# FP4 unpack in pairs of tiles at both ends of the attention stage, and row maxima as a 97th row of the score stacks

**Trace summary.** One profiled execution on the slowest core, in us unless ns is written; L12 is line 12 of the kernel. 1 busy time (PEld: TensorE's weight loads), 2 busy tenths in 40 slices (PEclk: granted clock), 3 DMA queues, 4 the chain that ended last, 5 costly groups with the idle time before them and its releaser, 6 DMA issues. The chain is left out here.

```text
span 845.0 us, 17637 instructions
## 1 busy us (share of the span) xinstructions
PE 753.4 (89%) x6062; PEld 427.4 (51%) x6062; DVE 638.3 (76%) x1114; ACT 449.3 (53%) x683; POOL 318.2 (38%) x346
## 2 busy tenths in 40 slices
PE   4699999999999999999998655988999899989997
PEld 4265555555655555555555332333455445545576
DVE  4458799889888988898868662998866887767641
ACT  3145666565656666666666424775444454444530
POOL 0334334333333333343333311796433433343421
PEclk9799999999999999999999766999999899999999
DMA  8400000000000000000000000000000100010011
GB/s 313 157 1 2 2 6 2 5 5 0 5 5 5 0 5 5 5 0 5 0 2 2 1 1 1 0 1 1 0 1 1 50 1 1 0 51 1 1 62 38
DMA packets 15944, 15.63 MB, mean 18 GB/s; under 512 B 9231, under 2 KB 9498, under 8 KB 15902
## 3 DMA queue, kind: packets, MB, share of 16 engines
q1 hardware_dynamic: 15902, 15.08, 5.5%
HBM read 10.88 MB, written 4.19 MB: 18 GB/s over the span
## 5 line engine op out<-in xcount | busy, mean ns | idle before, releaser
L1155 PE MATMUL bank<-w_high,v_gu 128*128 128x512 f16 x352 | 139.1, 395 | 17.7 <-DVE gate L1205 7.2
L1205 DVE SCALAR_TENSOR_TENSOR gate<-bank,s_gu,gate 128x512 f32<-128x512 f32 x132 | 97.9, 742 | 54.6 <-PE bank L1156 51.6
L1156 PE MATMUL bank<-w_low,v_gu 128*128 128x512 f16 x352 | 137.2, 390 | 0.0
L835 ACT ACTIVATE xprob<-bank 128x1024 f32<-128x1024 f32 x64 | 65.5, 1024 | 43.0 <-PE bank L404 43.0
L1305 POOL TENSOR_TENSOR up_last<-up,up_last 128x512 f32<-128x512 f32 x44 | 56.3, 1280 | 79.2 <-ACT up_last L1240 68.4
L674 DVE TENSOR_REDUCE xneg_max<-bank 128x8 f32<-128x1024 f32 x64 | 77.8, 1216 | 9.1 <-PE bank L394 9.1
L1155 PEld LDWEIGHTS bank<-w_high,v_gu 128*128 128x128 f16 x352 | 34.6, 98 | 98.8 <-issue 29.6
L1295 POOL TENSOR_TENSOR h<-gate,up_last 128x512 f32<-128x512 f32 x44 | 60.4, 1373 | 45.1 <-ACT gate L1245 44.3
L1240 ACT ACTIVATE up_last<-bank,s_gu 128x512 f32<-128x512 f32 x44 | 30.4, 690 | 88.1 <-PE bank L1156 88.1
L348 PE MATMUL bank<-w_high,z_high 128*128 128x512 f16 x192 | 74.9, 390 | 1.5 <-DVE z_low L710 1.5
L349 PE MATMUL bank<-w_low,z_high 128*128 128x512 f16 x192 | 74.2, 386 | 0.0
(11 more groups left out here) (151 smaller groups left out, 1742.5 us busy)
## 6 DMA issues: line engine op xcount, KB each, us to landing
out<-ctx_all SPq DMA_DIRECT2D x16, 256.0 KB, 2.1
x_all<-in_x SPq DMA_DIRECT2D x1, 3584.0 KB, 22.2
raw_w<-in_L_attn_Wqkv_w SPq DMA_DIRECT2D x3, 1024.0 KB, 10.3
bias<-in_L_attn_Wqkv_b SPq DMA_DIRECT2D x1, 768.0 KB, 14.5
words<-in_L_ffn_gate_up_packed SPq DMA_DIRECT2D x11, 64.0 KB, 2.0
x_all<-in_x SPq DMA_DIRECT2D x1, 512.0 KB, 13.3
words<-in_L_ffn_down_packed SPq DMA_DIRECT2D x11, 32.0 KB, 2.1
selectors<-in_consts SPq DMA_DIRECT2D x1, 320.0 KB, 2.9
```

The costliest lines, as they stand in the source:

```text
L835: nc.scalar.activation(xprob[:, j::4].rearrange("p u g q -> p u (g q)"), x01[:].rearrange("p (u n) -> p u n", u=2), ACT.Exp).then_inc(a4_a ...
L1155: nc.tensor.matmul(unit_bank(n, m)[:], values, z_high[:, n % 2, g, :], start=True, stop=False)
L1156: nc.tensor.matmul(unit_bank(n, m)[:], values, z_low[:, n % 2, g, :], start=False, stop=True).then_inc(t_pe.sem, 1)
L1205: nc.vector.scalar_tensor_tensor(acc[:, slot, :], unit_bank(n, m)[:], s_gu[:, w * IT:(w + 1) * IT, :][:, it, g:g + 1], acc[:, slot, :], AL ...
```

**Timings so far.**

| | before |
|---|---|
| median of 3 runs | 845.3 us (843.98 to 845.56) |
| the profiled execution | 846.78 us, span 845.0 us |
| PE busy | 753.4 us (89%) |
| DVE busy | 638.3 us (76%) |
| ACT busy | 449.3 us (53%) |
| POOL busy | 318.2 us (38%) |
| granted TensorE clock, mean | 0.96 |

**Task.**

```python
x = x + attn(layernorm(x), Wqkv, bqkv)            # 16 sequences x 128 tokens x 512, 16 heads of 32, rotary, causal
x = x + xattn(layernorm(x), ctx, ctx)             # 32 query heads of 16, 8 key/value heads, softmax over 128
# feed-forward: weights are FP4 codes, 8 to an int32, one f16 scale per row and 128 inputs
nib = w[:, :, None] >> (4 * arange(8)) & 15
w   = FP4_LUT[nib].reshape(out, in) * repeat(scales.T, 128, axis=1)
h   = silu(x @ w_gate.T) * (x @ w_up.T)           # 1408 hidden units = 11 tiles of 128
y   = h @ w_down.T
x = x + y / sqrt(mean(y * y) + 1e-6)
```

**Modification.**

- No turn of the loop unpacks. Turns 0, 1, 2, 15, 16 and 17 each unpack two tiles (the last one only one): the bit operations take two tiles' columns at once, the rest goes tile by tile. The words of the first pair are loaded in the first block.
- `dn_rows` is written with a stride and read in order, where it was written in order and read with a stride.
- The matmuls with the selector, the tables `max_cols` and `xmax_cols` and the multiplies that filled them are gone. The maxima are transposed as they are ([128, 16] and [128, 32], f32), copied to f16 rows by ACT, and a DMA on SP's queue moves the rows into one partition of the query stack (row 96 for self attention, rows 48 and 112 for cross), against a row of ones in the key stack.
- PE, DVE, ACT and POOL have a new order within the turn.
- `wd_low` in the feed-forward stage has a buffer of its own, where it was written over `w_down`.

```diff
+        words = sb("words", [P, 2, FP4_WORDS], I32)
...
+        def load_words(sp, i):
+            for w in range(tiles_of(i)):
+                sp.dma_start(words[:, w, 0:2 * D // 8].rearrange("p (w c) -> p w c", w=2), gu_tiles[2 * i + w]).then_inc(loaded["words"], 16)
+                sp.dma_start(words[:, w, 2 * D // 8:].rearrange("p (t c) -> p t c", t=KD), dn_tiles[2 * i + w]).then_inc(loaded["words"], 16)
...
-        q_stack = sb("q_stack", [3 * HD, NH, P], F16, tmp)
-        k_stack = sb("k_stack", [3 * HD, NH, P], F16, tmp)
+        q_stack = sb("q_stack", [3 * HD + 1, NH, P], F16, tmp)
+        k_stack = sb("k_stack", [3 * HD + 1, NH, P], F16, tmp)
         neg_max = sb("neg_max", [P, NH], F32, tmp)
-        max_cols = sb("max_cols", [P, 4, P], F16, tmp)
-        max_rows = sb("max_rows", [P, 4 * P], F16, tmp)
+        max_rows = sb("max_rows", [NH, P], F16, tmp)
...
+        xmax_rows = sb("xmax_rows", [2 * NH, P], F16, tmp)
...
+        BATCH_TURNS = (0, 1, 2, NB - 1, NB, NB + 1)
...
-        def in_loop(t):
-            return not isinstance(t, int)
+        def batch(t):
+
+            return BATCH_TURNS.index(t) if isinstance(t, int) and t in BATCH_TURNS else None
...
             def self_scores_t(j):
                 s = score[j % 2][:].rearrange("p (h q) -> p h q", h=4)
                 nc.tensor.matmul(s, ident16, bc(mask_kq, 1, 4), start=True, stop=False, skip_group_check=True)
-                nc.tensor.matmul(score[j % 2][:], sel_a[:, j, :], max_rows[:], start=False, stop=False, skip_group_check=True)
                 for i in range(4):
                     last = nc.tensor.matmul(s[:, i, :], k_stack[:, 4 * j + i, :], q_stack[:, 4 * j + i, :],
                                             start=False, stop=(i == 3), skip_group_check=True)
@@ -398,16 +420,8 @@
             def cross_scores_t(j):
                 for u, bank in ((0, x0), (1, x1)):
                     rows = slice(64 * u, 64 * (u + 1))
-                    nc.tensor.matmul(bank[:], sel_a[rows, j, :], xmax_rows[rows, :], start=True, stop=False)
-                for u, bank in ((0, x0), (1, x1)):
-                    rows = slice(64 * u, 64 * (u + 1))
-                    last = nc.tensor.matmul(bank[:], xk_stack[rows, j, :], xq_stack[rows, j, :, :], start=False, stop=True)
+                    last = nc.tensor.matmul(bank[:], xk_stack[rows, j, :], xq_stack[rows, j, :, :], start=True, stop=True)
                 last.then_inc(a4_pe.sem, 1)
-
-            def maxima(cols, bank16, steps):
-                for i in range(4):
-                    last = nc.tensor.transpose(bank16[:, i * P:(i + 1) * P], cols[:, i], ident16)
-                last.then_inc(steps.sem, 1)
...
+            def gate_up_transposes(w):
+                i = batch(t)
+                pe.wait_ge(*u_dve.after(i, "code3"))
+                pe.wait_ge(*(u_act.after(i, "gu0") if w else t1_free(t)))
+                for n in range(2 * KD):
+                    last = nc.tensor.transpose(t1_16[:, n * P:(n + 1) * P], code[:, w, n].rearrange("p k l -> p (k l)").bitcast(F16), ident16)
+                last.then_inc(u_pe.sem, 1)
...
             zs = extra_z(t)
+            if exists(d):
+                pe.wait_ge(*a3_dve.after(d, "m3"))
+                pe.wait_ge(*(unpacked(t - 1, "gu") if batch(t - 1) is not None else a3_act.after(d, "ks")))
+                nc.tensor.transpose(t1[0:2 * NH, 0:P], xneg_max[:], ident).then_inc(a4_pe.sem, 1)
...
+                pe.wait_ge(*shift_rows.after(d, "cross1"))
+                pe.wait_ge(*a3_dve.after(d, "m3"))
                 cross_scores_t(0)
...
+                nc.tensor.transpose(t0[0:NH, 0:P], neg_max[:], ident).then_inc(a2_pe.sem, 1)
...
+            if has_tile(t, 0):
+                gate_up_transposes(0)
...
+                pe.wait_ge(*shift_row.after(a, "self"))
+                pe.wait_ge(*a2_dve.after(a, "m2"))
+                self_scores_t(0)
...
+            if has_tile(t, 1):
+                gate_up_transposes(1)
+            project(2, q0, (2,))
+            if has_tile(t, 1):
+                down_transposes(1)
...
             def unpack(k):
-                i = t - FIRST
+                i = batch(t)
+                n = tiles_of(i)
                 if k == 0:
-                    dve.wait_ge(loaded["words"], (i + 1) * WORDS)
+                    dve.wait_ge(loaded["words"], i * WORDS + n * WORDS // 2)
                 else:
                     dve.wait_ge(*u_dve.after(i, f"code{k - 1}"))
-                half_words = words[:].bitcast(U16)
+                half_words = words[:, 0:n].bitcast(U16)
                 left = 9 - 4 * k
                 shift = ALU.logical_shift_left if left >= 0 else ALU.logical_shift_right
-                nc.vector.tensor_scalar(magnitude[:], half_words, abs(left), 0x0E00, shift, ALU.bitwise_and).then_inc(u_dve.sem, 1)
-                nc.vector.tensor_scalar(sign[:], half_words, 12 - 4 * k, 0x8000, ALU.logical_shift_left, ALU.bitwise_and).then_inc(u_dve.sem, 1)
+                nc.vector.tensor_scalar(magnitude[:, 0:n], half_words, abs(left), 0x0E00, shift, ALU.bitwise_and).then_inc(u_dve.sem, 1)
+                nc.vector.tensor_scalar(sign[:, 0:n], half_words, 12 - 4 * k, 0x8000, ALU.logical_shift_left, ALU.bitwise_and).then_inc(u_dve.sem, 1)
                 if k == 0:
-                    dve.wait_ge(*u_pe.after(i - 1, "gu"))
+                    dve.wait_ge(*u_pe.after(i - 1, "gu1"))
                 dve.wait_ge(*u_dve.after(i, f"sign{k}"))
-                nc.vector.tensor_tensor(code[:, :, k, :], magnitude[:].rearrange("p (n l) -> p n l", l=P // 4),
-                                        sign[:].rearrange("p (n l) -> p n l", l=P // 4), ALU.bitwise_or).then_inc(u_dve.sem, 1)
-
-            def down_rows():
-                i = t - FIRST
+                nc.vector.tensor_tensor(code[:, 0:n].rearrange("p w n k l -> p (w n) k l")[:, :, k, :],
+                                        magnitude[:, 0:n].rearrange("p w (n l) -> p (w n) l", l=P // 4),
+                                        sign[:, 0:n].rearrange("p w (n l) -> p (w n) l", l=P // 4), ALU.bitwise_or).then_inc(u_dve.sem, 1)
+
+            def down_rows(w):
+                i = batch(t)
                 dve.wait_ge(*u_dve.after(i, "code3"))
+                dve.wait_ge(*(u_pe.after(i - 1, f"down{w}")))
                 for n in range(KD):
-                    last = nc.vector.tensor_scalar(dn_rows[:, n, :].rearrange("p (l k) -> p l k", k=4), dn_code[:, n].bitcast(F16),
-                                                   s_dn[:, i, n:n + 1], FP4_UNIT, ALU.mult, ALU.mult)
+                    last = nc.vector.tensor_scalar(dn_rows[:, w, n, :].rearrange("p (l k) -> p k l", k=4), code[:, w, 2 * KD + n].bitcast(F16),
+                                                   s_dn[:, 2 * i + w, n:n + 1], FP4_UNIT, ALU.mult, ALU.mult)
                 last.then_inc(u_dve.sem, 1)
...
+            if batch(t) is not None:
+                unpack(0)
...
-            if in_loop(t):
-                unpack(0)
-            if exists(a):
-                q_copy(1, t1_16)
-                self_max(0)
-            if in_loop(t):
-                unpack(1)
-            if exists(a):
-                self_max(1)
-            if in_loop(t):
-                unpack(2)
...
-            if in_loop(t):
-                unpack(3)
...
+            if has_tile(t, 0):
+                down_rows(0)
...
-                dve.wait_ge(*a4_pe.after(c - 1, "max"))
-                dve.wait_ge(*a3_dve.after(c, "m3"))
-                nc.vector.tensor_tensor(xmax_cols[:, :, :, 0:NH], bc(xneg_max[:].rearrange("p (u h) -> p u h", u=2), 1, 4),
-                                        bc(delta_a, 2, 2), ALU.mult).then_inc(a3_dve.sem, 1)
...
+                act.wait_ge(*shift_rows.after(d - 1, "cross1"))
+                act.wait_ge(*a4_pe.after(d, "max"))
+                nc.scalar.copy(xmax_rows[:], t1[0:2 * NH, 0:P]).then_inc(a4_act.sem, 1)
...
+        def sp_turn(sp, t):
+            a, d = t - 1, t - 3
+            if exists(d):
+                sp.wait_ge(*a4_act.after(d, "max"))
+                sp.wait_ge(*a3_pe.after(d, "s3"))
+                for u in range(2):
+                    sp.dma_start(xq_stack[64 * u + 3 * XD:64 * u + 3 * XD + 1, :, :, :].rearrange("o j g q -> o (j g) q"),
+                                 xmax_rows[NH * u:NH * (u + 1), :]).then_inc(shift_rows.sem, 16)
+            if exists(a):
+                sp.wait_ge(*a2_act.after(a, "max"))
+                sp.dma_start(q_stack[3 * HD:3 * HD + 1, :, :], max_rows[:]).then_inc(shift_row.sem, 16)
+            if batch(t) is not None and batch(t) + 1 < len(BATCH_TURNS):
+                sp.wait_ge(*u_dve.after(batch(t), "sign3"))
+                load_words(sp, batch(t) + 1)
...
+                nc.vector.memset(k_stack[3 * HD:3 * HD + 1, :, :], 1.0).then_inc(pads_zeroed, 1)
...
+                nc.gpsimd.memset(xk16[:, :, 3, 0:1], 1.0).then_inc(pads_zeroed, 1)
...
```

(191 more changed lines are left out.)

231 lines of the change are left out of this document (74 added, 157 removed).

**Effect.** New time over old: 0.9747, so faster.

The changed kernel took 824.17 us (median of 4 runs, 823.3 to 826.25) beside 845.43 us for the kernel before on the same chip: a ratio of 0.9747, 95% interval 0.9731 to 0.9764. The profiled execution took 824.46 us and has a span of 822.7 us.

The account below looks back on a forecast made before the run. The prediction took PE to set the pace in the middle of the attention stage. Its terms, -42 us in the loop, -3 in turns 3 and 18 and +22 at the ends, gave -23 us: 822 us, between 808 and 838.

Parts of the forecast that it names:

- 42 us in the loop: Attention loop: each of eleven turns loses 1.8 us of unpack and 2.0 us of maxima work, together 42 us.
- 22 us at the ends: End turns of attention: five and a half unpack batches put back 20 to 30 us, less some 5; the sum used 22.
- The removed matmuls: Every full attention turn: four self selector matmuls and four cross pairs go, each 0.22 us of PE issue.
- The unpack out of the loop: Attention loop: a tile's unpack costs only about 1.8 us a turn, most of its vector work being hidden behind PE.
- short chain of the maxima: Full attention turns: the widening multiply with its 0.54 us wait and 0.2 us of transposes go; about 2.0 us with the matmuls.
- some of the wait coming back: Full attention turns: part of the saved wait returns as the wait for the small DMA; no size given.
- a little over half was hidden: End turns: a batch costs DVE 8 to 9 us, 12 with slow scaling; about half is hidden.
- the forecast 5: End turns: they too lose some 5 us of PE work, taken off the 20 to 30 us put back.
- the reason for the slow scalings: Unpack on DVE: scalings took 817 ns, reading with a stride of 32 elements; read in order, 0.2 to 0.4 us.
- The strongest counter-case: Scalings stay at 0.8 us, six end turns stretch 12 us each, DMA late every turn: about 853 us; any slowdown had chance 0.10.

**Why the prediction was right, and which of its steps was wrong.**

The main cause of the gain is the PE (TensorE) time of the removed selector matmuls, the ones that added the negated maxima to the transposed scores. With that time put back into the changed kernel it took 850.64 us instead of 824.17 us: 26.5 us, more than the whole gain of 21.3 us. Most of it shows in the loop turn of the attention stage, where PE sets the pace: 28.57 us before, 24.66 us after, 42.4 us in eleven turns. The six end turns that now unpack, with the new order there, gave back 21.6 us. The forecast of 822 us (808 to 838) met 824.17 us, and both of its large terms, 42 us in the loop and 22 us at the ends, were measured as 42.4 and 21.6 us. Their reasons were only partly right, and that they came out so close is in part luck.

Four kernels in the new order do not delay `z1_low` (the low halves of the normed inputs, which PE waits for) in the loop. They share out 2.64 of the 3.91 us of a loop turn; the rest is what separates them from the kernel before (loop turns in us):

| new order | selector matmuls' PE time kept | without it |
|---|---|---|
| unpack in the loop, behind `z1_low` | 27.30 | 25.58 |
| unpack at the ends | 26.38 | 24.66 |

- **The removed matmuls: 1.72 us, as forecast.** The prediction took 1.76 us from eight issues of 0.22 us. With that PE time put back into the changed kernel the loop turn rose to 26.38 us; with the unpack in the loop it made the same 1.72 us, and the kernel took 841.38 instead of 814.13 us. That is the largest part.
- **The unpack out of the loop: 0.92 us, not 1.8.** The prediction read 1.8 us from the 28.57 us of a loop turn against the 26.80 us of turn 15, which had no unpack, in the old order. In the new order the same move is worth 0.92 us, in both columns, so this term was sized at twice its worth. Two neighbouring turns do not give the price of an item: in the kernel with the unpack in the loop behind `z1_low` a loop turn with unpack took 25.48 us and turn 15 without it 25.74 us.
- **The new order and the short chain of the maxima: 1.27 us.** The prediction added the matmuls, a wait of 0.54 us and 0.2 us of transposes and took off an unstated part for the DMA, 2.0 us in all, which leaves about 0.24 us beside the matmuls. The kernel before took 28.57 us, and the new order with the unpack in the loop and the matmuls' PE time kept 27.30 us. PE's recorded waits fell by as much: 10.3 us in seven turns before (1.5 us a turn), 1.1 us in seven turns there (0.2 us). The two errors, 0.9 us too much for the unpack and 1.0 us too little here, nearly cancelled. How the 1.27 us divide between the order and the shorter chain was not tried.
- **The order is also what lets the maxima pay in the loop.** Changed alone, in the old order, they brought the loop turn to 28.04 us only and the kernel to 842.42 us: PE then waited 1.2 us a turn for the cross rows' DMA and 0.3 us for the self rows'. In the new order the self rows have the projections and a cross block ahead of them, the cross rows' transposes stand at the very start of the turn, and the loop shows no wait for a DMA. The prediction's "some of the wait coming back" is true of the old order and of the ends: in turns 16 to 18 PE of the changed kernel waits three times for the cross rows, 6.7 us in total.
- **The ends cost what was forecast, for a smaller return than was thought.** The prediction's words for the unpack, 20 to 30 us less 5 us of PE work, give 15 to 25 us, and its sum used 22. Against the kernel before, turns 0 to 2 and 15 to 18 grew by 21.6 us, in three parts that the profiled executions show. The unpack made 20.4 us: the kernel with the unpack in the loop behind `z1_low` has those turns 9.7, 5.2 and 5.5 us shorter (turns 0 to 2, turn 15, turns 16 to 18). DVE's busy time in them is 45 us higher in the changed kernel, so a little over half was hidden, as forecast. The lost matmuls gave 6.3 us back there, near the forecast 5. The new order with the rows by DMA took 7.6 us, 6.0 of them in turns 16 to 18 (81.16 against 75.18 us, both without unpack and with the matmuls' PE time). That last cost had no term in the prediction. It is why, with that PE time kept and the unpack in the loop, the new order made the kernel only 4.7 us faster (841.38 against 846.07 us on the same chip).
- **The move of the unpack was no gain.** Against the kernel with the unpack in the loop behind `z1_low` (814.13 us) it took 10.0 us off the loop and put 20.4 us on the ends. So the changed kernel is 10 us slower than it would be with the unpack left there. The whole gain is that of the maxima and of the order.
- **The step that failed outright is the reason for the slow scalings.** The prediction said that they took 817 ns because they read with a stride of 32 elements, and that read in order they would take 0.2 to 0.4 us. They do average 424 ns now, but with the old stride put back they average 453 ns and the kernel takes 825.89 us. It goes with GpSimd (POOL) beside them: with the old stride four scalings took 1.03 us with POOL idle, 2.03 us beside one pair of its multiplies, and 3.03 us in the kernel before, where POOL ran tensor operations from 386.92 to 389.66 us beside scalings from 386.76 to 389.79 us. The Trainium skill, in SBUF — State Buffer, section SBUF: two separate sides, says that VectorE and GpSimd share a pair of ports under an exclusive lock, held for a whole instruction. The traces agree for these operations: beside POOL's additions of 1.27 us the bit operations of 0.25 us took 1.06 and 1.31 us too, and 0.25 us again a few us later.
- **The strongest counter-case**, 853 us with slow scalings and a DMA that is late in every turn, did not come. Its two conditions each exist, though: the DMA was late in every turn of the old order, and DVE operations slowed four- to fivefold beside POOL at the start of a turn. With the first unpack round ahead of `z1_low` in every loop turn PE waited 2.6 us a turn and the kernel took 845.5 us, though it had the cheap maxima. The changed kernel has that same position in its six end turns, in four of them beside POOL's additions, and PE waits there for `z1_low` 0.4 us in turn 1, 2.2 us in turn 2 and 3.1 us in turn 15. The kernel with the unpack in the loop behind `z1_low` has 0.2 us of such waits in those turns. How much of the ends' 20 us another position would save was not tried.

Part of the first 3.2 us is none of the unpack's: the row of ones is set on VectorE by a memset over one partition of 1.76 us, and PE waits for it at its start (7.4 us, where it waited 5.7 us for z before). The kernel with the same memset and no unpack at the ends reaches that point 1.2 us later than the kernel before.

**What to carry to other kernels.**

Measure what an item costs by taking it out of the order in which it will run: the same unpack seemed to cost 1.8 us a turn by two neighbouring turns of the old order, cost 0.9 us when it was taken out of the new one, and 3.2 us (27.85 us against 24.66) where it stood ahead of the one result that PE waits for. On the engine that paces a stage count issues; on the others ask for the place, since an engine that is busy 24.06 of 25.48 us held up next to nothing, while a 2.6 us delay at the wrong place in each of eleven turns cost 31 us in the kernel (845.5 against 814.13). An order tuned for the loop can cost at the ends (here 7.6 us), so read both. Before work is moved to turns that are not paced by the same engine, compare with the kernel that keeps it where it is but reorders it.

**What the runs showed of the hardware.**

- VectorE operations can be held for as long as GpSimd's instructions run: uint16 operations of 0.25 us on 128x384 took 1.06 and 1.31 us, and a group of four scalings 3.03 instead of 0.92 to 1.03 us, each beside f32 tensor operations of GpSimd that ended with them within 0.3 us. Not every operation is slowed: the subtraction that makes `z1_low`, with one input from a PSUM bank, took 0.69 us beside the same additions and 0.68 to 0.69 us without them. A stride of 32 elements on an f16 read of 128 columns cost 0.03 us a scaling (1.03 against 0.92 us for four).
- A DMA of 4 KB from 16 partitions into one took 1.8 us (cross) and 1.7 us (self) from issue to landing. The Trainium skill, in DMA: Bandwidth & Descriptors, section Anatomy of one DMA — SWDGE (gpsimd) path, gives about 2.0 us as the fixed part of a transfer issued on GpSimd's path; these went through SP's queue and took a little less.
- A wait of PE of 2.6 us at the start of a turn could cost more than its length. In the kernel that had one in every loop turn the granted clock was 1.00 (2.4 GHz throughout) in eight of eleven turns, of 27.85 us or less, and 0.94 in the mean in the other three. Those took 29.4 us, with 512-column matmuls at 0.61 to 0.63 instead of 0.38 us for a while after the wait. That is the lower level of 1.2 GHz.
